# Lookups ordered couple by couple, couples transposed four steps ahead, and another choice of row steps in a recommendation tower

## What was changed

Each couple's ids get a load of their own, ahead of that couple's table; VectorE makes the one-hot matrices couple by couple, and TensorE finishes one couple's lookup before the next. Couples 5 to 8 of the first half are transposed up to four steps ahead of their first use in place of one (`NEAR`), the first couple of the second half eight steps ahead (`FIRST_LEAD`). There are 48 row steps as before, 16 and 32, but other blocks; ten are now summed by ScalarE in the first half (ten before) and eighteen in the second (fifteen before), eight by VectorE (ten before), twelve by GpSimd (thirteen before, all of them in the second half). The network of the first half goes into later steps, gathers are ordered with a lead of 20 steps against GpSimd's sums, and five warm-up matmuls are issued in place of nine.

```diff
@@ -34,7 +34,7 @@
 FIELD_ORDER = LOOKED_UP_FIELDS + tuple(f for f in range(FIELDS) if f not in LOOKED_UP_FIELDS)
 LOOKED_UP = len(LOOKED_UP_FIELDS) // 2
 LOOKUP_BLOCKS = 8
-LOOKUP_COLS = (2 * LOOKED_UP + 1) * HB
+LOOKUP_COLS = LOOKUP_BLOCKS + 2 * LOOKED_UP * HB
 
 QUADS = COUPLES // 4
 CHUNKS = 16
@@ -46,23 +46,23 @@
 MLP_LOAD_CHUNK = 4
 
 
-ROW_BLOCKS = (((8, 1), (9, 1), (11, 1), (12, 1), (14, 1), (14, 2), (15, 1), (15, 2)),
-              ((4, 0), (5, 0), (6, 0), (8, 0), (9, 0), (9, 1), (10, 0), (10, 1), (11, 0), (12, 0), (12, 1), (12, 2),
-               (13, 2), (14, 0), (14, 1), (15, 0)))
-
-ROW_FROM = (9, 1)
-ROW_RATE = (0.7, 1.3)
+ROW_BLOCKS = (((9, 1), (11, 1), (12, 1), (13, 2), (14, 1), (14, 2), (15, 1), (15, 2)),
+              ((4, 0), (5, 0), (6, 0), (7, 0), (8, 1), (9, 0), (9, 1), (10, 0), (11, 0), (11, 1), (12, 1), (13, 0),
+               (13, 2), (14, 0), (14, 2), (15, 2)))
+
+ROW_FROM = (17, 2)
+ROW_RATE = (3.15, 1.4)
 ROW_SLOTS = 6
 ROW_PARTS = 4
-PART_STEPS = 0.9
-
-DVE_ROWS_AT = ((0, 3, 5, 7, 12, 13), (1, 6, 12, 21))
-
-
-POOL_ROWS_AT = ((), (2, 4, 5, 8, 10, 15, 16, 17, 20, 26, 27, 29, 31))
-GATHER_LEAD = 30
-
-WARM_UPS = 9
+PART_STEPS = 0.8
+
+DVE_ROWS_AT = ((1, 6, 7, 9), (2, 10, 15, 26))
+
+
+POOL_ROWS_AT = ((12, 13), (3, 4, 8, 13, 14, 17, 23, 25, 29, 30))
+GATHER_LEAD = 20
+
+WARM_UPS = 5
 T_SLOTS = 3
 SUM_STEPS = 4
 SUM_LAG = 3
@@ -72,9 +72,11 @@
 FILL_STEPS = 32
 DENSE_STEP = 58
 MLP_LOADS = 10
-MLP_AT = (5, 13, 17, 24, 41)
-NEAR = 9
+MLP_AT = (16, 17, 22, 41, 50)
+NEAR = 5
 COUPLE_LEAD = 4
+
+FIRST_LEAD = 8
 
 TWO_FROM = (12, 0)
 
@@ -212,7 +214,8 @@
         while c < COUPLES:
 
             near, count = h == 0 and c < NEAR, 2 if c >= TWO_FROM[h] else 1
-            at = max(h * N_STEPS + first_steps(h)[c] - (1 if near else COUPLE_LEAD), at)
+            lead = 1 if near else FIRST_LEAD if h and c == 0 else COUPLE_LEAD
+            at = max(h * N_STEPS + first_steps(h)[c] - lead, at)
             behind = [k for k in range(at - 2, at + 1) if any(item[0] == "sums" for item in after.get(k, []))]
             due(at if near or not behind else behind[-1], "couple", h, c, count)
             c += count
@@ -364,8 +367,10 @@
         onehot = [[prod[:, c, 0, :], prod[:, c, 1, :], row_prod[:, c // 2, c % 2, :]] for c in range(LOOKUP_BLOCKS)]
 
         lookup_sb = pij[:, :, :, :].rearrange("p h c b -> p (h c b)")[:, 0:LOOKUP_COLS].bitcast(I32)
-        ids_all = lookup_sb[:, 0:2 * LOOKED_UP * HB].rearrange("p (f b) -> p f b", b=HB)
-        row_of = lookup_sb[:, 2 * LOOKED_UP * HB:2 * LOOKED_UP * HB + LOOKUP_BLOCKS].bitcast(F32)
+        row_of = lookup_sb[:, 0:LOOKUP_BLOCKS].bitcast(F32)
+
+        def lookup_ids(m):
+            return slice(LOOKUP_BLOCKS + 2 * m * HB, LOOKUP_BLOCKS + 2 * (m + 1) * HB)
 
         ps = ctx.enter_context(nc.psum_tensor("ps", [P, 8, BATCH], F32))
         ACC, TP = 6, 7
@@ -382,7 +387,7 @@
         mlp_loaded = sem("mlp_loaded")
         gathered = [[sem(f"gathered{h}_{c}") for c in range(COUPLES)] for h in range(HALVES)]
         chunk_loaded = [sem(f"chunk_loaded{c}") for c in range(CHUNK_SLOTS)]
-        lookup_in_loaded = sem("lookup_in_loaded")
+        lookup_in_loaded = [sem(f"lookup_in_loaded{c}") for c in range(LOOKED_UP)]
         tables_loaded = [sem(f"tables_loaded{c}") for c in range(LOOKED_UP)]
         onehot_ready = sem("onehot_ready")
         looked_up = sem("looked_up")
@@ -431,8 +436,9 @@
                              k_chunks[k % CHUNKS]).then_inc(chunk_loaded[slot], 16)
 
             sp.dma_start(ids_sb[:, :, :], ids).then_inc(ids_loaded, 16)
-            sp.dma_start(lookup_sb, lookup_in).then_inc(lookup_in_loaded, 16)
             for c in range(LOOKED_UP):
+                own = slice(0 if c == 0 else lookup_ids(c).start, lookup_ids(c).stop)
+                sp.dma_start(lookup_sb[:, own], lookup_in[:, own]).then_inc(lookup_in_loaded[c], 16)
                 sp.dma_start(tbl[:, c], lookup_tables[c]).then_inc(tables_loaded[c], 16)
             mlp_loads = [
                 (w1d_raw[:, :], w1_dense), (dense_raw[:, :], dense_t),
@@ -600,12 +606,11 @@
             dve.wait_ge(sel_ready, 1)
             nc.vector.memset(sel[0:D, STRIP - 2:STRIP - 1], 1.0).then_inc(sel_ready, 1)
             nc.vector.memset(sel[D:P, STRIP - 1:STRIP], 1.0).then_inc(sel_ready, 1)
-            dve.wait_ge(lookup_in_loaded, 16)
-            for c in range(LOOKUP_BLOCKS):
-                nc.vector.tensor_scalar(prod[:, c, :, :], ids_all[:, 0:4, :].rearrange("p (j f) b -> p j (f b)", j=2),
-                                        row_of[:, c:c + 1], None, ALU.is_equal).then_inc(onehot_ready, 1)
-                nc.vector.tensor_scalar(onehot[c][2], ids_all[:, 4:6, :].rearrange("p f b -> p (f b)"),
-                                        row_of[:, c:c + 1], None, ALU.is_equal).then_inc(onehot_ready, 1)
+            for m in range(LOOKED_UP):
+                dve.wait_ge(lookup_in_loaded[m], 16)
+                for c in range(LOOKUP_BLOCKS):
+                    nc.vector.tensor_scalar(onehot[c][m], lookup_sb[:, lookup_ids(m)], row_of[:, c:c + 1], None,
+                                            ALU.is_equal).then_inc(onehot_ready, 1)
             dense_lo_parts = ((dense_x, dense_raw, P // 2, P), (dense_w, w1d_raw, P // 4, P // 2),
                               (dense_w, w1d_raw, 3 * P // 4, P))
             for item in PLAN:
@@ -655,18 +660,17 @@
                         pe.wait_ge(taken, 1)
 
             def look_up():
-                for c in range(LOOKUP_BLOCKS):
-                    for m in range(LOOKED_UP):
-                        pe.wait_ge(onehot_ready, 2 * c + (2 if m == 2 else 1))
-                        pe.wait_ge(tables_loaded[m], 16)
+                for m in range(LOOKED_UP):
+                    pe.wait_ge(tables_loaded[m], 16)
+                    for c in range(LOOKUP_BLOCKS):
+                        pe.wait_ge(onehot_ready, m * LOOKUP_BLOCKS + c + 1)
                         for x in range(2):
                             mm = nc.tensor.matmul(ps[x * D:(x + 1) * D, LOOKUP_BANK[m], 0:HB],
                                                   tbl[:, m, x * LOOKUP_BLOCKS * D + c * D:
                                                       x * LOOKUP_BLOCKS * D + (c + 1) * D],
                                                   onehot[c][m][:, x * HB:(x + 1) * HB],
                                                   start=(c == 0), stop=(c == LOOKUP_BLOCKS - 1))
-                        if c == LOOKUP_BLOCKS - 1:
-                            mm.then_inc(looked_up, 1)
+                    mm.then_inc(looked_up, 1)
 
             def transpose_couples(h, first, count):
                 u = COUPLE_USE[h, first]
@@ -824,8 +828,7 @@
     w = w[:, _np.array([slot_pairs(h) for h in range(HALVES)])]
 
     lookup_ids = a["ids"][:HB, list(FIELD_ORDER[:2 * LOOKED_UP])].T.reshape(1, -1)
-    rows = _np.zeros((P, HB), _np.float32)
-    rows[:, :LOOKUP_BLOCKS] = _np.arange(P * LOOKUP_BLOCKS).reshape(P, LOOKUP_BLOCKS)
+    rows = _np.arange(P * LOOKUP_BLOCKS, dtype=_np.float32).reshape(P, LOOKUP_BLOCKS)
 
     def table_blocks(t):
         return _np.concatenate([t, _np.zeros((P * LOOKUP_BLOCKS - len(t), D), t.dtype)]).reshape(P, LOOKUP_BLOCKS * D)
@@ -834,7 +837,7 @@
         return _np.tile(_np.concatenate([x, _np.zeros_like(x)]), (P // (2 * DENSE), 1))
 
     arrays = {
-        "lookup_in": _np.concatenate([_np.tile(lookup_ids, (P, 1)), rows.view(_np.int32)], axis=1),
+        "lookup_in": _np.concatenate([rows.view(_np.int32), _np.tile(lookup_ids, (P, 1))], axis=1),
         "lookup_tables": _np.stack([_np.concatenate([table_blocks(a[f"tbl_{f}"]) for f in fields_of(c)], axis=1)
                                     for c in range(LOOKED_UP)]),
         "ids": a["ids"].reshape(BT, P, FIELDS).transpose(1, 2, 0),
```

## What the kernel has to compute

```python
e = jnp.stack([tbl_f[ids[:, f]] for f in range(32)], axis=1)      # 512 x 32 x 64; tables of 1000 to 125000 rows
rows, cols = np.triu_indices(32, k=1)
pij = jnp.einsum('bpe,dpe,bpd->bp', e[:, rows, :], kernel, e[:, cols, :])   # kernel 64 x 496 x 64
z = pij @ W.T + b                                                 # 512 x 256
h = jnp.concatenate([z, dense_ctx], axis=1)                       # 512 x 272
h = jnp.maximum(h @ W_top1 + b_top1, 0.0)
h = jnp.maximum(h @ W_top2 + b_top2, 0.0)
y = h @ W_top3                                                    # 512 x 1
```

## Baseline

| | before |
|---|---|
| time, median of 3 runs | 230.85 us (230.78 to 232.5) |
| profiled execution, its own time | 232.04 us |
| its span | 230.1 us |
| TensorE matmul busy | 215.9 us, 94% |
| VectorE busy | 172.0 us, 75% |
| ScalarE busy | 117.2 us, 51% |
| GpSimd busy | 157.3 us, 68% |
| products on VectorE (steps and row steps) | 80 at 1216 ns, 48 at 1215 ns |
| row sums on VectorE | 10 at 1207 ns |
| row sums on ScalarE | 400 pieces of 64, 95.6 us, 16 pieces for each of 25 row steps |
| gathers, issue to landing | median 2.8 us |

### Profiler output for the unedited kernel

One profiled execution on the slowest core, in us unless ns is written; L12 is line 12 of the kernel. 1 busy time (PEld: TensorE's weight loads), 2 busy tenths in 40 slices (PEclk: granted clock), 3 DMA queues, 4 the chain that ended last, 5 costly groups with the idle time before them and its releaser, 6 DMA issues.

```text
span 230.1 us, 4626 instructions
## 1 busy us (share of the span) xinstructions
PE 215.9 (94%) x1506; PEld 126.3 (55%) x1506; DVE 172.0 (75%) x164; ACT 117.2 (51%) x845; POOL 157.3 (68%) x200
## 2 busy tenths in 40 slices
PE   6499889999999999999869999999999999999996
PEld 6165656644655456564546277563665335364583
DVE  0950686669997999889897839689689999988120
ACT  2002100013915262099855849258499699998221
POOL 5887777777777777777777778888888630785000
PEclk9769999999999999999999999999999999999999
DMA  6911535356956644534263133531053222200000
GB/s 207 401 58 26 127 112 161 76 167 216 322 172 202 181 118 123 126 112 117 64 195 95 36 109 120 182 100 19 0 205 95 77 110 93 91 0 4 0 0 0
DMA packets 11017, 26.58 MB, mean 116 GB/s; under 512 B 3121, under 2 KB 3761, under 8 KB 10994
## 3 DMA queue, kind: packets, MB, share of 16 engines
q1 hardware_dynamic: 7282, 22.49, 29.5%
q0 software_dynamic: 3712, 3.81, 8.0%
HBM read 26.29 MB, written 0.00 MB: 114 GB/s over the span
## 4 chain that ended last, share of the span: by engine, by line
PE 83%; ACT 7%; DMA 3%; issue 3%; DVE 2%; SPq 1%; DVEq 0%
PE ps L715 31%; PE ps L708 17%; PE ps L737 15%; PE ps L663 5%; ACT row_prod L524 5%; PE ps L680 4%; DMA emb<-in_lookup_tables 3%; PE ps L746 3%; PE ps L792 3%; PE ps L802 3%; DVE prod L589 1%; PE ps L810 1%; ACT et L509 1%; DVE row_prod L579 1%; PE ps L691 0%
## 5 line engine op out<-in xcount | busy, mean ns | idle before, releaser
L472 POOL DMA_INDIRECT emb<-in_tbl,ids_sb x116 | 114.7, 988 | 36.1 <-issue 34.4
L589 DVE TENSOR_TENSOR prod<-ps,et 128x1024 f32<-128x1024 f32 x80 | 93.9, 1216 | 29.6 <-PE ps L715 29.4
L524 ACT ACTIVATE row_prod<-row_prod 128x64 f32<-128x64 f32 x400 | 95.6, 242 | 21.9 <-DVE row_prod L579 21.9
L715 PE MATMUL ps<-et,kw 64*128 64x256 f32 x640 | 82.4, 389 | 5.4 <-issue 2.6
L715 PEld LDWEIGHTS ps<-et,kw 64*128 64x128 f32 x640 | 60.7, 186 | 32.4 <-issue 29.4
L524 ACT ACTIVATION_READ_ACCUMULATOR row_prod<-row_prod 128x1 f32 x400 | 75.2, 188 | 0.0
L579 DVE TENSOR_TENSOR row_prod<-ps,emb 128x1024 f32<-128x1024 f32 x48 | 56.6, 1215 | 8.5 <-PE ps L708 8.5
L489 POOL TENSOR_TENSOR row_prod<-row_prod 128x512 f32<-128x512 f32 (+4 forms) x65 | 39.4, 607 | 15.7 <-DVE row_prod L579 11.5
L708 PE MATMUL ps<-kw,et 64*128 64x512 f32 x192 | 49.0, 611 | 0.0
L737 PE MATMUL ps<-prod,sel 128*32 128x512 f32 (+1 forms) x384 | 38.9, 527 | 0.0
L509 ACT ACTIVATE et<-ps 128x512 f32<-128x512 f32 (+1 forms) x19 | 9.4, 493 | 42.6 <-PE ps L680 42.6
(11 more groups left out here) (39 smaller groups left out, 71.3 us busy)
## 6 DMA issues: line engine op xcount, KB each, us to landing
kw<-in_k_chunks SPq DMA_DIRECT2D x32, 512.0 KB, 4.0
emb<-in_tbl,ids_sb POOLq DMA_INDIRECT x116, 2.8
emb<-in_lookup_tables SPq DMA_DIRECT2D x3, 512.0 KB, 6.9
w_sb<-in_w_t SPq DMA_DIRECT2D x2, 768.0 KB
w_sb<-in_w SPq DMA_DIRECT2D x2, 512.0 KB
pij<-in_lookup_in SPq DMA_DIRECT2D x1, 896.0 KB, 4.7
w1d_raw<-in_w_dense SPq DMA_DIRECT2D x1, 256.0 KB
dense_raw<-in_dense_t SPq DMA_DIRECT2D x1, 256.0 KB
```

Of the source, the lines that this page charges most:

```text
L472: pool.indirect_dma_start(emb[:, bt, (2 * c + x) * D:(2 * c + x + 1) * D], None, tables[f], bass.IndirectOffsetOnAxis(ids_sb[:, f, bt:bt + ...
L524: last = nc.scalar.activation(pairs, pairs, ACT.Copy, accum_out=row_sums[:, h * HBT + STEPS[h][i][4], row:row + 1])
L589: nc.vector.tensor_tensor(prod[:, a % PROD_SLOTS, :, :].rearrange("p j (g b) -> p j g b", b=HB), t.rearrange("p j (g b) -> p j g b", b=HB) ...
L715: last = nc.tensor.matmul(t[:, jj, x * HB:(x + 1) * HB], kw[own, (own_at + x) * P:(own_at + x + 1) * P], et[own, right, cols(h)], start=Tr ...
```

## A guess before measuring

The prediction took the start, with TensorE on the lookups, and the 128 steps, with TensorE and VectorE alternating, as the limits: 230.85 - 2 (start) - 2 (VectorE sums) + 0.5 (ScalarE sums), about 227.3 us, range 223.5 to 231.

## Timing with the edit

Run time went down by 1.3%.

| | before | after |
|---|---|---|
| time, median | 231.09 us (230.78 to 232.5, 4 runs) | 228.98 us (227.05 to 233.41, 4 runs) |
| ratio, 95% interval | | 0.987 (0.983 to 0.992) |
| span of the profiled execution | 230.1 us | 227.9 us |
| VectorE, ScalarE, GpSimd busy | 172.0, 117.2, 157.3 us | 171.7, 128.7, 151.7 us |

The change makes the kernel faster by about 1.3%: one of the four runs after, 233.41 us, is a slow one, and the ratio is of the fast runs alone. The two profiled executions took 232.04 and 229.74 us by their own time, 0.8 to 1 us above their medians, so a trace shows one execution and not the median. The timeline of the start after, against the earlier trace rows: the lookups begin at 5.84 us, the twelfth gather (the last of couple 5) goes out at 18.60, the first step starts at 19.74, and TensorE stands 0.69 us for couple 6 before its transpose at 27.70.

What follows compares the result with a forecast made beforehand.

Steps and rivals of the forecast that it cites:

- the start: Start of the kernel: first step near 18.5 us, 4.5 us earlier; 2 us counted as gained by the seventeenth step.
- The step that the gathers come no earlier and so most of the early start is given back: Start: GpSimd issues a gather every 1.25 us, couple 5's last at 21.40, so most of the 4.5 us is lost.
- The step that TensorE stands some 3 us for couple 6: After the fifth step: TensorE wants couple 6 near 25.5 us, it lands at 29.2, a wait of some 3 us.
- The seventeenth step: First half: this step, at 50.23 us before, should start near 48.3, 2 us gained.
- The step that two row sums fewer on VectorE give 1.5 to 2 us late in the first half: Late first half, VectorE the limit: two sums fewer at 1.2 us each give up to 2.4 us, counted 1.5 to 2.
- The step that ScalarE's three further row sums cost 0.5 us in the second half: Second half: three more rows, about 3.8 us each, on ScalarE, already full at 180 to 200 us; 0.5 us lost.

## Afterwards

### Why the prediction held in its sum and missed in its terms

The kernel took 228.98 us where 227.3 us were forecast, within the range of 223.5 to 231, and faster as forecast. That the sum came out near the truth is in part luck: the start was worth more than its term, the second half gained where a loss was counted, and a loss at the border of the halves (the last steps of the first and the first of the second), which the sum did not have, took back more than both. In the lines below, the lead is how much earlier VectorE starts its n-th product (one for each of the 128 steps) than in the trace of the kernel before.

**The main cause of the gain.** The change is faster because the lookups end earlier, and because the steps of the first half wait less for copies and row sums. In the trace of the changed kernel the lead was 3.33 us at the first product, 4.41 at the 17th and 6.02 at the 61st; the border of the halves took it down to 1.48 at the 69th, and 2.18 us reached the end. Each part gains by itself. With the new start alone, in the kernel before, the products from the 16th to the last ran 3.35 us early, and the time was 229.29 us, a ratio of 0.990 (0.980 to 0.999). With the rest of the change alone, the start of before put back, the last product ran 4.02 us early, 0.71 of them because TensorE came to full pace earlier in the lookups, and the time was 227.87 us, a ratio of 0.986 (0.979 to 0.992). By their times the rest alone and the whole change (0.987) can't be told apart. Both together, with TensorE at full clock through the steps, ran 4.95 us early (226.56 us, with the dense inputs split at an earlier step).

**The step that the gathers come no earlier and so most of the early start is given back.** This step failed. It took the pace of GpSimd's gathers before as given. Before, one gather took 4.32 us, from 10.54 to 14.86, while VectorE ran its comparisons; cutting the wide comparisons in two, with the same loads, made it 1.28 us and brought the twelfth gather from 21.40 to 18.95 us. In the changed kernel the twelfth goes out at 18.60. The first step, forecast for 18.5 us, started at 19.74 (before 23.07), and the first product 3.33 us early. Width is not all of it: with the new start alone the comparisons were as narrow, and one gather still took 3.26 us. In three traces, two with wide and one with narrow comparisons, the held-up gather ended 0.1 us after VectorE's last comparison (14.86 against 14.73, 14.88 against 14.76, 13.76 against 13.64). The Trainium skill, "SBUF — State Buffer", section "SBUF: two separate sides", says that a VectorE operation in a mode that takes the port it shares with GpSimd keeps GpSimd from writing descriptors. The traces agree by these ends, though most gathers beside the narrow comparisons took only 1.28 us; that the comparisons run in such a mode is inferred. Gathers still bind somewhat: couple 8, landing at 38.3 us, is on the chain that ended last.

**The step that TensorE stands some 3 us for couple 6.** The mechanism was right, the size was not. TensorE stood 0.69 us for it in the changed kernel. The sixth product lost 1.35 us (its lead fell from 3.33 to 1.98), and the ninth had it back (3.38): the couples transposed early need no wait for ScalarE's copy later. With these couples transposed one step ahead the lead was the same at the first and at the seventeenth product, 4.62 us. The seventeenth step was forecast 2 us early, and its product came 4.41 us early.

**The step that two row sums fewer on VectorE give 1.5 to 2 us late in the first half.** This term held: with the rest of the change alone the lead grew by 1.6 us from the 17th to the 61st product (2.17 to 3.78), 1.1 of them between the 59th and the 61st, where VectorE makes one row sum (1.21 us) in place of two (2.33). In the changed kernel it grew by 1.6 as well. What was not foreseen is who is next: in the run with the dense inputs split earlier, ScalarE, which sums 56 row pieces without a break (6.68 us) before it copies the couple that TensorE wants for the second half. There 6.15 us of lead became 4.24, at full clock. In the changed kernel ScalarE was done with these pieces 1.57 us before it could copy, so there it was not the limit.

**The step that ScalarE's three further row sums cost 0.5 us in the second half.** The second half as a whole came out with the other sign: in every kernel with the new choice of row steps the lead grew by 0.7 us from the 69th product to the last. ScalarE was less full at 180 to 200 us than before, 18.49 of 20 us against 19.70, though it had more to do in the half. No run took ScalarE's further sums alone.

**What the sum left out.** The border of the halves, where 4.5 us of lead went, and there TensorE's clock above all. In the profiled execution it fell to half (0.50 granted, 1.2 of 2.4 GHz) at about 114 us, for some 6.8 us. By estimate, from how long the same transposes, steps and sums take at full clock in other traces, this cost 2.8 us. It fits the lead at the 69th product, 1.48 us, and 4.24 in the kernel that split the dense inputs earlier and kept its clock. Two other executions of the changed kernel, with 0.992 for their mean granted clock in place of 0.985, took 228.22 and 227.05 us, the profiled one 229.74. Before the fall TensorE had stood 2.16 us for VectorE, but so long a stand is not needed: in two traces, the kernel before with narrower comparisons and the changed kernel with couples one step ahead, the clock fell after stands of 0.8 us, and in the kernel before, with the new start alone and with the rest alone it stayed full after the same stands. So the fall is not the change's own: the kernel before with nothing but narrower comparisons lost 2.8 us to it at the same border. What sets it off, and whether the longer stand makes it likelier, stays open.

VectorE was late there because one of the three subtractions that split the dense inputs took 2.01 us in place of 0.68 beside one of GpSimd's new row sums; by estimate some 1.1 us of this reached the steps behind. The Trainium skill, "SBUF — State Buffer", section "Who interferes with whom", says that a VectorE operation with both inputs in SBUF contends with a GpSimd operation that reads SBUF. The trace agrees with 2.01 us, against 0.69 us when it ran apart; yet in two other traces a subtraction that began during such an add took 0.69 us, so the overlap does not cost the same each time.

### What to carry to other kernels

Read off when each engine starts its n-th piece of the same work in both traces: the difference shows at which piece a gain is made and where it is given back, which busy shares do not. Two changes that are each worth 3.3 us need not be worth 6.6: here they gave 4.95 in one run, where ScalarE's row sums ahead of a copy were next in line, and 2.18 in the trace of the change itself, where a slow subtraction and a half clock were. When two kernels show the same lead at a piece, look in each trace at what was waited for there, before one reason is given for both. And before a pace is taken as fixed in a sum, look at what runs beside its slowest piece: the change may move that too.

### What the runs showed of the hardware

- VectorE's comparisons slow GpSimd's gathers: 0.94 us each alone, 1.28 beside back-to-back comparisons of 128x512, 1.39 and 1.81 beside wider ones, and single ones of 3.26, 4.32 and 4.33 us that lasted until VectorE's comparisons were done. In the changed kernel the same narrow comparisons held up none for longer than 1.28 us, so the long hold-up does not come every time; what decides it stays open.
- A stretch of half clock of some 6.8 us in the middle of the kernel cost 2.8 us, measured in the kernel before with narrower comparisons and estimated in the changed kernel, in steps that TensorE limits. In the kernel with couples one step ahead one of 3.4 us cost some 1.2 us, by estimate: that long ScalarE, with nothing else to do, waited for the transposes.
- With the same program at the start, the first product on VectorE came 3.09 to 4.62 us earlier than before in the four kernels with the new start, by when TensorE reached full pace in the lookups. With the start of before, and other steps behind it, it came 0.71 us earlier.
